# Flamingo block on one core: groups of 8 heads by 4 batches in place of 16, token tiles of 32 tokens by 4 batches

### What does this kernel compute?

```python
# layer 0, x and ctx: [16, 128, 256]; 16 heads of 8 tokens; k: [16, 256]
v = layernorm(x)
kv = v[:, :, :, None, :] * ctx[:, :, None, :, :]          # [b, h, i, j, l], 8 x 8 pairs of tokens
y = irfft(rfft(kv, 512) * rfft(k, 512), 512)[..., :256]   # causal convolution along l
y = y + kv * bias
mix = einsum('bhijl,bhil->bhjl', y, ctx)
x = x + tanh(g_xattn) * mix
# experts
n = layernorm(x)
w, sel = top_k(n @ Wr, 2); gate = softmax(w) scattered over 8 experts
out = x + tanh(g_ffn) * sum_e gate[e] * (n @ We[e] + be[e])
```

### What does the change do?

A group is now eight heads (64 tokens) of four batches, and a tile of 128 rows is 32 tokens of four batches in place of 128 tokens of one. There are eight groups of two tiles, each with 8 units. The number of heads, convolutions and units stays. The first unit stands in slot 20, and there are 84 slots in place of 92. All of the context stays in SBUF (it was held for two groups at a time), the first loads are smaller, one tile begins (VectorE normalises the first, ScalarE the second), and the tables of slots are set anew. The sums of the experts go round a ring of eight tiles. The host lays out x, the context and the output by the new tiles.

```diff
-G = B // BG
 LB = L // P
-HALF = 2
-BH = BG // HALF
-QUADS = 4
-QH = H // QUADS
-UNITS = BG * E // 2
+NB = LB * BG
+QH = 4
+QS = QH * J
+TILES = B * S // P
+NT = 2
+G = TILES // NT
+HG = NT * QH
+HEADS = G * HG
+PER_TILE = E // 2
+UNITS = NT * PER_TILE
...
 LAG = 12
-SLOTS = H + LAG + G * UNITS
+FIRST_UNIT = HG + LAG
+SLOTS = FIRST_UNIT + G * UNITS
+RING = 8
...
-WARM_UP, WARM_MORE = 24, 8
+WARM_UP, WARM_MORE = 16, 4
...
-AT_STATS, AT_ROOT, AT_SCALES, AT_NORM = (0, 1), (3, 1), (5, 1), (5, 1)
-AT_V = (10, 1)
-AT_BIASED, AT_SKIP, AT_SKIP_SUM = (11, 1), (12, 1), (15, 1)
-AT_MIX, AT_RESIDUAL, AT_ROOT1, AT_NORM1 = (4, -1), (4, -1), (5, -1), (6, -1)
-AT_XN, AT_ROUND, AT_REST = (9, -1), (9, -1), (8, -1)
-AT_ROUTE, AT_TOP, AT_GATES, AT_GATES_T = (10, -1), (10, -1), (11, -1), (14, -1)
...
-WE_ROUND, WE_REST, WE_ODD = 4, 12, 9
+AT_STATS, AT_ROOT, AT_SCALES, AT_NORM = ((-11, 0), (-10, 0)), (-10, 0), (-9, 2), (-9, 2)
+AT_V, AT_BIASED, AT_SKIP, AT_SKIP_SUM = (-5, 5), (-4, 6), (0, 8), (-1, 8)
+AT_MIX, AT_RESIDUAL, AT_ROOT1, AT_NORM1 = (12,), ((12,), (13,)), (13,), (14,)
+AT_XN, AT_ROUND, AT_REST = (17,), (17,), (16,)
+AT_ROUTE, AT_TOP, AT_ROUND_GATES, AT_GATES_T, AT_BIAS = (18,), (18,), (20,), (22,), (23,)
+AT_REDUCE, POOL_NINTH = ((4,), (8,)), ((5,), (9,))
...
+AT_TANH, AT_GAINS, WE_ROUND, WE_REST, WE_ODD = 2, 4, 7, 10, 11
...
-        w_sb = sb("w_sb", [P, LB * BG, H, J])
-        vT = sb("vT", [P, 2, LB, BG, S])
-        cT = sb("cT", [P, 2, LB, BG, S])
+        w_sb = sb("w_sb", [P, NT * NB * QH, J])
+        vT = sb("vT", [P, 2, NT, LB, BG, QS])
+        cT = sb("cT", [P, G, NT, LB, BG, QS])
...
-                after(sp, z_s, H * (g - 1))
-                after(sp, kv_s, H * (g - 1) - 1)
-                after(sp, ninth_s, QUADS * (g - 1))
-                sp.dma_start(cT[:, g % 2], ctxt_in[g]).then_inc(cT_in[g], 16)
+                sp.dma_start(cT[:, g].rearrange("p t n b s -> p (t n b s)"), ctxt_in[:, g]).then_inc(cT_in[g], 16)
...
+            for t in range(NT):
+                sp.dma_start(x_sb[:, t:t + 1], x[:, t:t + 1]).then_inc(x_tile_in[t], 16)
             load_ctxT(0)
-            load_toep(0)
+            load_toep(0, 0, 2)
...
-            dve.wait_ge(x_half_in[0], 16)
             row_stats(0)
+            scales(0, 0)
+            dve.wait_ge(shift_s, 1)
+            dve.tensor_scalar(v_sb[:, 0], x_sb[:, 0], rstd[:, 0:1], shift[:, 0:1], ALU.mult, ALU.add).then_inc(v_first_s, 1)
             row_stats(1)
-            dve.wait_ge(x_half_in[1], 16)
-            row_stats(2)
-            scales(0, 0)
-            row_stats(3)
             scales(0, 1)
-            dve.wait_ge(shift_s, 2)
-            for b in range(BH, BG):
-                dve.tensor_scalar(v_sb[:, b], x_sb[:, b * L:(b + 1) * L], rstd[:, b:b + 1], shift[:, b:b + 1],
-                                  ALU.mult, ALU.add).then_inc(v_first_s, 1)
             dve.wait_ge(turn_s, turn_count(V, 0, 0))
-            dve.tensor_copy(vT[:, 0, :, 0:BH, :], T[0][:].rearrange("p (n b) s -> p n b s", n=LB)).then_inc(vT_first_s, 1)
+            dve.tensor_copy(vT[:, 0, 0].rearrange("p n b s -> p n (b s)"), turn_bank(V, 0, 0)[:, 0:LB]).then_inc(vT_first_s, 1)
             pairs(dve, 0, 0).then_inc(first_kv_s, 1)
```

More of the change, by code:

```diff
@@ L77 @@
-WE_ROUND, WE_REST, WE_ODD = 4, 12, 9
[L78 to L89, removed]
+TAIL = HEADS - FIRST_UNIT + 1
+TAIL_BANKS = (1, 3, 4, 2, 0)
+WARM_UP, WARM_MORE = 16, 4
+WE_PARTS = E // 2
+AT_STATS, AT_ROOT, AT_SCALES, AT_NORM = ((-11, 0), (-10, 0)), (-10, 0), (-9, 2), (-9, 2)
@@ L92, in unit_at, with due, first_due @@
+def due(slot, at):
+    if len(at) > 1 and slot == at[1]:
+        return (1,)
+    g, h = divmod(slot - at[0], HG)
+    return (g,) if h == 0 and 0 <= g < G and (g > 1 or len(at) == 1) else ()
+def first_due(slot, at, first):
+    return due(slot, at) + ((0,) if slot == first else ())
 def unit_at(slot):
-    k = slot - H - LAG
+    k = slot - FIRST_UNIT
     return (divmod(k, UNITS),) if 0 <= k < G * UNITS else ()
 def unit_bank(k):
-    return k % UNIT_BANKS if k < TAIL else (k - TAIL) % (UNIT_BANKS + Y_BANKS)
+    return k % UNIT_BANKS if k < TAIL else TAIL_BANKS[(k - TAIL) % len(TAIL_BANKS)]
@@ L120, with scale_count, turn_of, turn_count @@
 V, MIX, XN = "v", "mix", "xn"
-TURNS = [(V, 0)]
+TURNS = [(V, 0, t) for t in range(NT)]
 for _slot in range(SLOTS):
     for _kind, _at in ((MIX, AT_MIX), (XN, AT_XN), (V, AT_V)):
[L124 to L134, removed]
+        TURNS += [(_kind, _g, 0) for _g in due(_slot, _at)]
+def scale_count(g, t):
+    return NT + g if g else t + 1
+def turn_of(kind, g, t):
+    return TURNS.index((kind, g, t if (kind, g) == (V, 0) else 0))
+def turn_count(kind, g, t=0):
+    return turn_of(kind, g, t) + 1
 def build(nc, x, bias, ctxt_in, g_xattn, g_ffn, toep_in, wr, we, be, out):
@@ L206, in build @@
[L206 to L211, removed]
+        mv = sb("mv", [P, TILES, 2])
+        sd = sb("sd", [P, TILES])
+        rstd = sb("rstd", [P, TILES])
+        shift = sb("shift", [P, TILES])
+        v_sb = sb("v_sb", [P, NT, L])
@@ new lines, in build @@
+        sd1 = sb("sd1", [P, NT])
+        rstd1 = sb("rstd1", [P, NT])
+        shift1 = sb("shift1", [P, NT])
+        xn = sb("xn", [P, NT, L])
+        xnT_hi = sb("xnT_hi", [P, 2, NT, LB, P], F32R)
+        xnT_lo = sb("xnT_lo", [P, 2, NT, LB, P], F32R)
+        logits_hi = sb("logits_hi", [P, NT, E])
+        logits = sb("logits", [P, NT, E])
+        top8 = sb("top8", [P, NT, 8])
+        idx8 = sb("idx8", [P, NT, 8], U32)
+        diff = sb("diff", [P, NT])
+        tdiff = sb("tdiff", [P, NT])
@@ L212, in build @@
+        wts = sb("wts", [P, NT, TOP])
+        hit = sb("hit", [P, NT * TOP, E])
+        gk = sb("gk", [P, NT, TOP, E])
+        gate = sb("gate", [P, 2, NT, E])
+        gate_parts = sb("gate_parts", [P, PARTS, NT, E])
+        gate_r = sb("gate_r", [P, NT, E], F32R)
+        gateT = sb("gateT", [PARTS * NT * E, P], F32R)
+        acc, acc2 = we_f[:, 0], we_f[:, 1]
         ge = sb("ge", [P, GES, F])
-        Y = [bank(f"Y{n}", [P, LB * BG, PAIR]) for n in range(Y_BANKS)]
+        Y = [bank(f"Y{n}", [P, NB, PAIR]) for n in range(Y_BANKS)]
@@ L216, in build @@
         M = [bank(f"M{n}", [P, 2, F]) for n in range(UNIT_BANKS)]
[L217 to L222, removed]
+        T = [bank(f"T{n}", [P, NT * LB, P]) for n in range(2)]
+        R = bank("R", [P, NT * F])
+        x_tile_in = [sem(f"x_tile_loaded{t}") for t in range(NT)]
+        x_in = [sem(f"x_loaded{n}") for n in range(G // 2)]
@@ L328, in _ @@
+            load_toep(2, 4, 8)
             sp.dma_start(wr_f[:], wr.rearrange("(n p) e -> p n e", p=P)).then_inc(wr_in, 16)
[L329 to L337, removed]
-            sp.wait_ge(be_zero, 1)
@@ L339, in _ @@
-            for n in range(PARTS * BG):
-                sp.dma_start(be_f[E * n:E * (n + 1), n % BG], be).then_inc(be_in, 16)
+            load_toep(3, 8, 12)
+            for k in range(2):
+                for n in range(LB):
+                    es_ = slice(E // 2 * k, E // 2 * (k + 1))
+                    sp.dma_start(we_f[:, n, es_], we[es_, P * n:P * (n + 1)].rearrange("e p f -> p e f")).then_inc(we_in[k][n], 16)
+                if k == 0:
+                    load_toep(4, 12, 16)
+                    load_x(1, 2 * NT, 4 * NT)
+                    load_ctxT(2)
+                    load_ctxT(3)
@@ L341, in _ @@
+            sp.wait_ge(be_zero, 1)
+            for n in range(PARTS * NT):
+                sp.dma_start(be_f[E * n:E * (n + 1), n % NT], be).then_inc(be_in, 16)
+            for n in range(2, G // 2):
+                load_x(n, 2 * NT * n, 2 * NT * (n + 1))
+                load_ctxT(2 * n)
+                load_ctxT(2 * n + 1)
             for slot in range(SLOTS):
-                for g in range(2, G):
-                    if slot == H * (g - 1) + 1:
-                        load_ctxT(g)
                 for g, u in unit_at(slot):
-                    if u % (UNITS // BG) == UNITS // BG - 1:
-                        b = u // (UNITS // BG)
-                        total = acc2[:, g % 2, b, :]
-                        if g == G - 1 and b == BG - 1:
+                    t, k = divmod(u, PER_TILE)
+                    if k == PER_TILE - 1:
+                        tile = NT * g + t
+                        total = acc2[:, tile % RING]
+                        if tile == TILES - 1:
@@ L351, in _ @@
                             sp.wait_ge(add_s, vector_units(G * UNITS))
-                            total = acc[:, g % 2, b, :]
+                            total = acc[:, tile % RING]
                         else:
-                            sp.wait_ge(total_s, BG * g + b + 1)
-                        sp.dma_start(out[g * BG + b], total).then_inc(out_s[g % 2][b], 16)
-            for g in (G - 2, G - 1):
-                for b in range(BG):
-                    sp.wait_ge(out_s[g % 2][b], 16 * (g // 2 + 1))
+                            sp.wait_ge(total_s, tile + 1)
@@ L360, in _ @@
```

(178 more changed lines are left out.)

488 lines of the change are left out of this document (231 added, 257 removed).

### Where does the old version spend its time?

How to read it: one execution, slowest core, us unless ns; L and a number is a source line. 1 busy time by engine, 2 the same in 40 slices (tenths; PEclk the granted TensorE clock), 3 DMA queues, 4 the chain that set the end, 5 groups by cost and what they waited for, 6 DMA issues and landing times.

```text
span 224.6 us, 2881 instructions
## 1 busy us (share of the span) xinstructions
PE 201.6 (90%) x844; PEld 143.9 (64%) x844; DVE 158.0 (70%) x309; ACT 91.5 (41%) x216; POOL 153.9 (69%) x185
## 2 busy tenths in 40 slices
PE   6788996794798899978999999989999899999994
PEld 6644662361475677745786776757876588788882
DVE  2757999989969784793868684796757837453334
ACT  3583695001932268036532222333531335744320
POOL 2197999999918699908819899929541555646860
PEclk9999999999999999999999999999999999999999
DMA  6899100200000004000000000000000000000001
GB/s 171 326 398 371 73 0 6 93 0 1 0 3 0 0 0 117 23 0 3 25 0 0 23 3 26 23 0 0 26 0 23 1 26 23 23 0 23 26 23 47
DMA packets 7166, 10.83 MB, mean 48 GB/s; under 512 B 1168, under 2 KB 5488, under 8 KB 7152
## 3 DMA queue, kind: packets, MB, share of 16 engines
q1 hardware_dynamic: 7152, 10.66, 14.0%
HBM read 8.56 MB, written 2.10 MB: 47 GB/s over the span
## 4 chain that ended last, share of the span: by engine, by line
PE 56%; DVE 18%; POOL 10%; issue 9%; ACT 4%; DMA 2%; DVEq 0%; SPq 0%; POOLq 0%; ACTq 0%
PE Y L660 13%; PE M L679 8%; PE M L681 8%; PE M L680 8%; PE Y L661 6%; POOL kv L291 5%; DVE mixT L798 5%; PE T L642 3%; POOL w_sb L377 3%; DVE z_sb L789 2%; PE R L704 2%; PE Y L679 2%; PE Y L680 2%; PE Y L681 2%; DVE stats L811 2%
## 5 line engine op out<-in xcount | busy, mean ns | idle before, releaser
L291 POOL TENSOR_TENSOR kv<-vT,cT 128x512 f32<-128x512 f32 x63 | 67.7, 1096 | 18.4 <-ACT vT L500 18.3
L660 PE MATMUL Y<-kv,toep 128*128 128x512 f32 x128 | 66.3, 599 | 10.0 <-DVE z_sb L789 4.9
L425 POOL TENSOR_TENSOR we_f<-we_f,ge 128x256 f32<-128x256 f32 x60 | 44.0, 734 | 33.8 <-issue 15.3
L789 DVE TENSOR_TENSOR z_sb<-Y,cT 128x512 f32<-128x512 f32 x64 | 42.9, 684 | 23.4 <-PE Y L661 23.4
L679 PE MATMUL M<-we_hi,xnT_hi 128*128 128x512 f32 x98 | 43.2, 441 | 3.9 <-DVE we_f L876 2.3
L661 PEld LDWEIGHTS Y<-kv,toep 128*128 128x128 f32 x128 | 24.2, 189 | 30.7 <-issue 30.7
L798 DVE TENSOR_REDUCE mixT<-z_sb 128x256 f32<-128x2304 f32 x16 | 40.7, 2544 | 1.1 <-PE T L642 0.8
L681 PE MATMUL M<-we_hi,xnT_lo 128*128 128x512 f32 x98 | 38.5, 393 | 0.0
L680 PE MATMUL M<-we_lo,xnT_hi 128*128 128x512 f32 x98 | 38.4, 392 | 0.0
L661 PE MATMUL Y<-kv,toep 128*128 128x256 f32 x128 | 38.0, 379 | 0.0
L660 PEld LDWEIGHTS Y<-kv,toep 128*128 128x128 f32 x128 | 23.0, 189 | 17.3 <-POOL kv L291 8.5
(11 more groups left out here) (94 smaller groups left out, 264.0 us busy)
## 6 DMA issues: line engine op xcount, KB each, us to landing
cT<-in_ctxt SPq DMA_DIRECT2D x4, 512.0 KB, 4.4
toep<-in_toep SPq DMA_DIRECT2D x4, 512.0 KB, 7.1
we_f<-in_we SPq DMA_DIRECT2D x2, 1024.0 KB, 12.7
out<-we_f SPq DMA_DIRECT2D x16, 128.0 KB, 1.7
x_sb<-in_x SPq DMA_DIRECT2D x3, 512.0 KB, 8.6
x_sb<-in_x SPq DMA_DIRECT2D x2, 256.0 KB, 3.6
be_f<-in_be SPq DMA_DIRECT2D x12, 8.0 KB
bias_row<-in_bias SPq DMA_DIRECT2D x1, 64.0 KB, 5.2
```

Of the source, the lines that this page charges most:

```text
L291: return eng.tensor_tensor(kv[:, h % KVS], vi, cj, ALU.mult)
L425: pool.tensor_tensor(acc2[:, g % 2, b], acc2[:, g % 2, b], ge[:, n % GES], ALU.add).then_inc(sum_s, 1)
L660: pe.matmul(y, toep[:, h, 0:P], m, start=True, stop=False)
L789: dve.tensor_tensor(z_sb[:, q % 2, h % QH, :, :, 0:J], Y[(H * g + h) % Y_BANKS][:].rearrange("p n (j i) -> p n j i", i=J), ci.broadcast_to ...
```

### What were the times without the change?

| | |
|---|---|
| median of 3 runs | 226.67 us (226.22 to 227.68) |
| the profiled execution's own time | 226.6 us |
| its span | 224.6 us |
| TensorE busy | 201.6 us, 90% |
| VectorE busy | 158.0 us, 70% |
| GpSimd busy | 153.9 us, 69% |
| ScalarE busy | 91.5 us, 41% |
| granted TensorE clock | 1.0 of full speed |

### Did it help?

Slower: a run takes 13.8% more time than it did.

The changed kernel takes 258.69 us (257.03 to 259.66, four runs) where the kernel before takes 227.18 us beside it: 1.138 times as long, with a 95% interval of 1.131 to 1.146. The forecast was 221.8 us.

What follows compares the result with a forecast made beforehand. VectorE bounds the kernel up to the first unit, TensorE after it. Terms of -10.4 + 10.3 - 4.5 - 3 - 1 + 2.7 + 1 gave about -5 us, so 221.8 us, range 217 to 227 us.

Steps and rivals of the forecast that it cites:

- twice as many groups: Behind the first unit: twice as many groups add gate transposes and small VectorE operations, about 1 us.
- way to the other side: Groups of 8 heads: GpSimd's lead cut to five heads, VectorE waiting for routing twice as often; 1 us bubbles, 230 us.
- The work that moves behind the first unit: TensorE stage: eight heads' convolutions 10.3 us, 16 transposes and 8 routing products 2.7 us, added group operations about 1 us.
- The start: Before the first unit: eight heads save 10.4 us, half the group work 4.5, first product 3, GpSimd's first skip product 1.
- The first product: Start of the kernel: needs one tile, not two halves of two rows; near 7 us for 10.18 us, 3 us earlier.
- four low parts of the weights: VectorE before the first unit: work done once, 3.8 us, which stays under the change.

### Why was the prediction wrong?

**The main cause.** The change gives a group's steps 8 slots where they had 16, and the gates of a group (the weights of each row's chosen experts) stand behind work for other groups in two queues that run their lists in order. On GpSimd they follow the skip products of the group three further on, which wait for bias products that VectorE reaches only in the slot of the first addition: GpSimd stood there 28.1 us in five waits. On ScalarE the copy of the transposed gates follows other groups' root, statistics and normalisation. TensorE, whose own list has the gate transpose and the expert bias between the units, waited 14.1 us for the one and 7.7 us for the other, 21.8 us in 11 waits, and its granted clock fell behind the waits: 0.95 of 2.4 GHz from the first unit on where the kernel before had 1.00 (20 us at 1.2 GHz, up to 10 us lost). The waits and the half clock are the 28 us by which this stretch (200.2 us) is longer than with the gates moved ahead in both lists (171.8 us, 2.3 us of waits, clock 1.00). With the gates so moved, and no operation left out, the kernel took 227.56 us for 258.69, 1.0025 times the kernel before (0.9984 to 1.0065).

**One queue was not enough.** With GpSimd's gate steps alone moved ahead the kernel took 248.2 to 254.8 us, and TensorE waited 16.4 us for ScalarE's copy. With the next group's rows transposed one slot earlier and the gates left in place it took 243.8 and 249.2 us, and the same wait was 14.9 us. ScalarE's copy was not moved alone.

**It is the order, not the size of the group.** The prediction put twice as many groups at about 1 us of small operations and gate transposes. No run measures that term alone, but with the gates moved ahead the kernel with the halved groups took as long as the kernel before. And the kernel before, with groups of 16 heads and its rows transposed one slot later, so that its bias products too stand in the slot of the first addition, went to 240.4 us from 226.4 us: 3.6 us of it lie before the first unit, the rest is 8.0 us of waits for the gate parts where it had 1.4 us, and half clock.

**The clock followed the waits.** With transposes of the identity put into the waits the granted clock was 1.00 from the first unit on, but the kernel still took 254.7 us, since the fill and the waits left were 27.3 us where the waits had been 21.8 us. Without waits and fill the stretch from the first unit on is 178.4 us in the changed kernel, 170.5 us with the fill and 169.5 us with the gates moved ahead; by that estimate the half clock cost 8 to 9 us and the waits some 19.5 us of the 28 us. The Trainium skill, "TensorE: Matmul & The Clock Gate" (HAM oscillation — how this bites in real kernels), describes a kernel in which TensorE's wait for each next load brings the half clock back, every time; the windows of this trace agree for waits on other engines, with 0.50 from 132 us on behind waits of 2.83 and 2.54 us.

**The step that failed.** The forecast's sum had no term for waits of TensorE behind the first unit. It came nearest in its way to the other side (230 us): GpSimd held up by the next group's transposed rows, and in-order VectorE by the routing, at 1 us in each of eight groups. That was another place, and a price without a source. The prediction named neither the gates behind the skip products in GpSimd's list nor ScalarE's list at all. There the stall cost some 28 us, between 5 and 6 us in each of the five groups that have a group three further on: the groups followed each other at 30 us, and at 25.0 us with the gates moved. The kernel before hid this. Its gates too stand behind skip products, and the gate parts held TensorE once, for 1.4 us; but its bias products stand one slot ahead of the first addition, and the change used up that slot. Of the order of each list within a slot, where bias products, additions, skip products and gates meet, the prediction says nothing.

**What was right.** The work that moves behind the first unit was put at 10.3 + 2.7 + about 1 us = 14 us; with the gates moved ahead that stretch is 171.8 us for 157.9 us, 13.9 us more. That it fits so closely is in part luck, since TensorE's waits there shrank from 5.6 to 2.3 us: without them it grew by some 17 us. A convolution and a unit cost 2.69 us, where they had cost 2.68 us.

**The other term that was mis-sized.** The start was to gain 10.4 + 4.5 + 3 + 1 = 18.9 us, a first unit at 47.8 us. The first product did come 3.6 us earlier (6.54 for 10.18 us), but the first unit came at 57.6 us, a gain of 9.1 us; in three further kernels that are alike up to there but for the place of small gate steps, it came at 53.2 to 58.3 us. The forecast took 3.8 us for VectorE's four low parts of the weights; they took 6.9 us, one of them 4.04 us, and TensorE lost time to waits of 3.2 and 3.7 us and to half clock behind each (0.85 over the stretch). Taking away the two waits that seemed to cause it (rows loaded before the weights, weights rounded earlier) made the kernel with the gates moved ahead 3.7 us slower, with the first unit at 58.5 us for 53.2 us: a VectorE operation of 0.16 us then took 3.93 us beside GpSimd's work, and TensorE stood 7.47 us before what came behind it. So even with the gates in order the change gains nothing here: some 13.5 us at the start, given back as 13.9 us behind it. How much of the start GpSimd costs VectorE in all was not measured by itself, and which of these made up how much of the missing gain stays open.

### What carries over to other kernels?

When a software pipeline is packed into fewer slots, read for each in-order engine the list of one slot, item by item, and ask of each item whose group it is and what it waits for: an item that is needed now must not stand behind one for a later group. In the kernel before, a stall of 1.4 us on the limiting engine was the sign that the order had no slack left: one slot less cost that kernel 14 us. And work taken from a stage that one engine bounds gains only if it doesn't come back at the same price in the next.

### What did the runs show of the hardware?

A VectorE operation with two inputs in SBUF can last as long as several GpSimd operations in a row: 0.16 us elsewhere in the same trace, 3.93 us beside the end of a subtraction and three pair products of 1.06 us each; the subtraction of the weights' low parts took 0.66 us or up to 4.04 us. The Trainium skill, "SBUF — State Buffer" (SBUF: two separate sides), says that of a VectorE operation with two SBUF inputs and a GpSimd operation that reads SBUF the one that starts first holds a shared pair of ports for its whole instruction, and the other blocks. The trace agrees in that VectorE's operation lasts while GpSimd works, and shows it doing so through several of GpSimd's instructions, not one; no run took GpSimd's operations away to prove that they are the cause.

The stretch up to the first unit differed by 5 us between four kernels that are alike up to there but for the place of small gate steps, and it went with the granted clock: the first unit began at 53.2 us where the clock up to it was 0.94, at 54.2 us at 0.91, and at 57.6 and 58.3 us at 0.85. Each was profiled once.
